# One-row bias matmuls against 128-row ones in a stack of four gated cross-attentions

## The chip, the cores and the metric

The kernel runs on one core of a Trainium2 chip. The metric is device time in microseconds of that core, as the median of several runs; lower is better. TensorE is called PE below, VectorE DVE, ScalarE ACT, GpSimd POOL, and SyncE, which here only issues transfers, SP.

## The reference

A residual stream x of 32 batches × 128 tokens × 128 features passes through four pairs of a gated cross-attention and a gated feed-forward layer, all in float32:

```python
x = x + tanh(g_xattn[i]) * xattn_i(layernorm(x), ctx)     # ctx: 32 x 77 x 128
x = x + tanh(g_ffn[i])   * ffn_i(layernorm(x))            # i = 0..3
```

The feed-forward layers are a soft mixture of 16 experts, a top-2 mixture of 8, a quantised gated layer and a switch layer of 8. The change touches the attentions only. Five vectors of 128 elements are added to the result of a projection in them:

```python
# xattn 0 (16 heads of 64):   out @ Wo   + bo
# xattn 1 (one head of 128):  v = ctx @ Wv + bv
# xattn 2 (16 heads of 8):    out @ Wout + bout
# xattn 3 (16 heads of 8):    V = ctx @ Wv + bv   and   out @ Wo + bo
```

## The kernel before

`bass_flamingo_gated_stack` first loads constants in a block of its own, and each sublayer then runs as a block with one instruction stream for each engine, ended by a barrier of all engines. Within the first block SP issues, one after the other, the first part of x, three weights of the first attention, the rest of x, `wo0` (L2319), and then the list `later` (L2321), whose first four entries are bias rows; ACT issues the list `small` (L2353), which holds the first bias row; POOL builds identity, mask and constant tiles by memset (from L2325). The first attention's block starts when all of that block's streams have ended.

Each attention works on one batch at a time: 32 batches, in 8 turns of 4 lanes, each lane with its own buffers and two banks of PSUM. The function `staggered` interleaves the lanes: a lane's work is cut into numbered places, the lanes run a quarter of the places apart, and every engine goes through the places in that fixed order. So each engine's instruction order is written out by the program, and an instruction that waits holds up everything behind it on its engine.

PE works in place order: transposes of the inputs, projections, scores, transposes of the probabilities, the mix with v, and the output projection. Between PE's steps ACT copies PSUM to SBUF and takes exponentials, and DVE does masks, maxima, sums and the residual. A float32 matmul with a stationary tile is two instructions in the trace (x2 where the program has one call); a transpose is one. Every matmul instruction has a weight load of its own (PEld in the trace).

The five biases are added inside PSUM: after the projection's matmuls with `stop=False`, one more matmul with a contraction of one row adds the outer product of `ones_row` (a 1×128 tile of ones, stationary) and one row of `rows` (1×5×128). There is one for each batch and bias:

- attention 0, L287, behind eight output-projection matmuls (L286); the next on PE are another lane's scores (L253)
- attention 1, L832, behind the v projection (L831); next are another lane's scores (L837), its transposed probabilities (L841), inputs (L824, L825), and the mix with v (L845), which waits for ACT's copy at L872
- attention 2, L1297, behind the output projection (L1296); next are transposed probabilities (L1258 for the context, L1267 for the tokens themselves; L1267 waits for ACT's copy at L1333, which stands behind an exponential at L1327)
- attention 3, L1482 behind the v projection (L1481), followed by L1528, a transpose; and L1538 behind the output projection (L1537), followed by transposes at L1511

ACT waits for L832 (its copies L861, L862, L863) and for L1482; DVE's residual waits for L287, L1297 and L1538.

Of the kernel before, what the change touches and what calls it, by code (L numbers as in the profile page):

```python
# [22 lines left out]
B, S, D = 32, 128, 128  # L23
SC = 77
# [13 lines left out]
def semaphores(nc, own, phase, names):  # L38
    found = {n: nc.alloc_semaphore(name=f"{phase}_{n}") for n in names.split()}
    own += found.values()  # L40
    return Names(**found)
# [95 lines left out]
def l0_attention(nc, ctx, m, io):  # L137
# [18 lines left out]
    def nth(turn, lane):  # L156
        return turn * LANES + lane + 1
# [4 lines left out]
    with ExitStack() as mem:  # L162
# [22 lines left out]
        ps = [mem.enter_context(nc.psum_tensor(f"a0_ps{l}", [128, 2, 512], F32)) for l in range(LANES)]  # L185
# [11 lines left out]
        def _(pe):  # L197
            def first(t, l):

                return isinstance(t, int) and t == 0 and l == 0  # L200
# [80 lines left out]
            def project_o(t, l):  # L281
                if first(t, l):
                    pe.wait_ge(m.s_wo0, 16)
                pe.wait_ge(half[1].ot, nth(t, l))
                for j in range(HH):
                    pe.matmul(ps[l][:, 0, 0:D], out_t[l][:, j, :], m.wo0[:, j, :], start=(j == 0), stop=False)  # L286
                pe.matmul(ps[l][:, 0, 0:D], m.ones_row[:], m.rows[0:1, m.row_bo0, :], start=False, stop=True  # L287
                          ).then_inc(s.y_ps, 1)

            staggered(pe, TURNS, LANES, PLACES, {  # L290
# [497 lines left out]
def l1_attention(nc, ctx, m, io):  # L788
# [9 lines left out]
    def nth(turn, lane):  # L798
        return turn * LANES + lane + 1

    with ExitStack() as mem:
# [10 lines left out]
        ps = [mem.enter_context(nc.psum_tensor(f"a1_ps{l}", [128, 2, 512], F32)) for l in range(LANES)]  # L812
        block = mem.enter_context(nc.Block())

        @block.sync
        def _(sp):
            load_context(sp, io, s, lane, c_in, TURNS)

        @block.tensor
        def _(pe):  # L820
            def inputs(t, l):
                pe.wait_ge(s.xn, nth(t, l))
                pe.wait_ge(c_in[l], 16 * t + 16)
                pe.transpose(ps[l][:, 0, 0:S], lane[l].xn[:], m.ident[:])  # L824
                pe.transpose(ps[l][:, 0, S:S + SC], lane[l].c[:], m.ident[0:SC, 0:SC]).then_inc(s.xt_ps, 1)  # L825

            def project(t, l):
                pe.wait_ge(s.xt, nth(t, l))
                pe.matmul(ps[l][:, 1, 0:S], m.wq1[:], lane[l].xt[:], start=True, stop=True)
                pe.matmul(ps[l][:, 1, S:S + SC], m.wk1[:], lane[l].ct[:], start=True, stop=True)  # L830
                pe.matmul(ps[l][0:SC, 1, 256:256 + D], lane[l].ct[:], m.wv1[:], start=True, stop=False)  # L831
                pe.matmul(ps[l][0:SC, 1, 256:256 + D], m.ones_row[:, 0:SC], m.rows[0:1, m.row_bv1, :],  # L832
                          start=False, stop=True).then_inc(s.qkv_ps, 1)

            def scores(t, l):
                pe.wait_ge(s.qkv, nth(t, l))
                pe.matmul(ps[l][:, 0, 0:SC], lane[l].qt[:], lane[l].kt[:], start=True, stop=True).then_inc(s.s_ps, 1)  # L837

            def transpose_p(t, l):
                pe.wait_ge(s.p, nth(t, l))  # L840
                pe.transpose(ps[l][0:SC, 1, 0:S], lane[l].p[:], m.ident[:]).then_inc(s.pt_ps, 1)  # L841

            def mix_v(t, l):
                pe.wait_ge(s.pt, nth(t, l))
                pe.matmul(ps[l][:, 0, 0:D], lane[l].pt[:], lane[l].v[:], start=True, stop=True).then_inc(s.o_ps, 1)  # L845

            staggered(pe, TURNS, LANES, PLACES, {0: inputs, 2: project, 5: scores, 8: transpose_p, 10: mix_v})
# [312 lines left out]
def l2_attention(nc, ctx, m, io):  # L1160
# [13 lines left out]
    ROWS = HH * (HD + 1)  # L1174
# [8 lines left out]
    def nth(turn, lane):  # L1183
        return turn * LANES + lane + 1
# [6 lines left out]
    with ExitStack() as mem:  # L1191
# [12 lines left out]
        ps = [mem.enter_context(nc.psum_tensor(f"a2_ps{l}", [128, 2, 512], F32)) for l in range(LANES)]  # L1204
# [11 lines left out]
        def _(pe):  # L1216
# [77 lines left out]
            def project_o(t, l):  # L1294
                pe.wait_ge(s.at, nth(t, l))
                pe.matmul(ps[l][:, 1, 0:D], lane[l].ot[:], m.wout2[:], start=True, stop=False)  # L1296
                pe.matmul(ps[l][:, 1, 0:D], m.ones_row[:], m.rows[0:1, m.row_bout2, :], start=False, stop=True  # L1297
                          ).then_inc(s.y_ps, 1)

            staggered(pe, TURNS, LANES, PLACES, {  # L1300
# [127 lines left out]
def l3_attention(nc, ctx, m, io):  # L1428
# [6 lines left out]
    ROWS = HH * (HD + 1)  # L1435
# [8 lines left out]
    def nth(turn, lane):  # L1444
        return turn * LANES + lane + 1

    with ExitStack() as mem:
# [10 lines left out]
        ps = [mem.enter_context(nc.psum_tensor(f"a3_ps{l}", [128, 2, 512], F32)) for l in range(LANES)]  # L1458
# [11 lines left out]
        def _(pe):  # L1470
# [6 lines left out]
            def project(t, l):  # L1477
                pe.wait_ge(s.xt, nth(t, l))
                pe.matmul(ps[l][:, 1, 0:SC], m.wk3[:], lane[l].ct[:], start=True, stop=True).then_inc(s.k_ps, 1)
                pe.matmul(ps[l][:, 0, 0:S], m.wq3[:], lane[l].xt[:], start=True, stop=True)  # L1480
                pe.matmul(ps[l][0:SC, 0, S:S + D], lane[l].ct[:], m.wv3[:], start=True, stop=False)  # L1481
                pe.matmul(ps[l][0:SC, 0, S:S + D], m.ones_row[:, 0:SC], m.rows[0:1, m.row_bv3, :],  # L1482
                          start=False, stop=True).then_inc(s.qv_ps, 1)

            def scores(k):
# [49 lines left out]
            def project_o(t, l):  # L1535
                pe.wait_ge(s.at, nth(t, l))
                pe.matmul(ps[l][:, 1, 0:D], lane[l].ot[:], m.wo3[:], start=True, stop=False)  # L1537
                pe.matmul(ps[l][:, 1, 0:D], m.ones_row[:], m.rows[0:1, m.row_bo3, :], start=False, stop=True  # L1538
                          ).then_inc(s.y_ps, 1)

            staggered(pe, TURNS, LANES, PLACES, {
# [703 lines left out]
def bass_flamingo_gated_stack(nc, io, out):  # L2245
    with ExitStack() as ctx:
        def sb(name, shape, dt=F32):
            return ctx.enter_context(nc.sbuf_tensor(name, shape, dt))

        m = Shared()  # L2250
# [3 lines left out]
        m.causal = sb("causal", [S, SC + S], BF16)  # L2254
        m.first_row = sb("first_row", [128, 128], BF16)
        m.minus_half = sb("minus_half", [128, 16])
        m.ones_row = sb("ones_row", [1, 128])
        m.wait_pad = sb("wait_pad", [128, 1])
        m.zero = sb("zero", [128, 1])
        m.g_raw = sb("g_raw", [128, 8])  # L2260
# [1 line left out]
        m.mask = sb("mask", [128, B * SC], U8)  # L2262
        m.maskneg = sb("maskneg", [128, B * SC], BF16)
        ROWS = "bo0 bv1 bout2 bv3 bo3".split()
        m.rows = sb("rows", [1, len(ROWS), D])
        m.row_bo0, m.row_bv1, m.row_bout2, m.row_bv3, m.row_bo3 = range(5)
        m.gq = sb("gq", [128, 1])
        m.gk = sb("gk", [128, 1])
# [15 lines left out]
        setup = semaphores(nc, [], "setup", "zero ident identb causal misc tanh vec hm")  # L2284

        small = [(m.g_raw[:, 0:4], io["g_xattn"].partition_broadcast(128)),
                 (m.g_raw[:, 4:8], io["g_ffn"].partition_broadcast(128)),
                 (m.rows[0:1, 0, :], io["L0_xattn_bo"].unsqueeze(0))]
        later = []
        for i, n in enumerate(("L1_xattn_bv", "L2_xattn_bout", "L3_xattn_bv", "L3_xattn_bo")):  # L2290
            later.append((m.rows[0:1, i + 1, :], io[n].unsqueeze(0)))
        later += [(m.mask[:], io["mask_BxS2_bk0"].rearrange("b s -> (b s)").partition_broadcast(128)),
                  (m.bqk1[:, 0:1], io["L1_xattn_bq"].unsqueeze(1)), (m.bqk1[:, 1:2], io["L1_xattn_bk"].unsqueeze(1)),
                  (m.bqk3[:, 0:1], io["L3_xattn_bq"].unsqueeze(1)), (m.bqk3[:, 1:2], io["L3_xattn_bk"].unsqueeze(1)),
# [8 lines left out]
        with ExitStack() as mem0:  # L2303
# [3 lines left out]
            with nc.Block() as block:  # L2307
# [15 lines left out]
                @block.gpsimd  # L2323
                def _(pool):
                    pool.memset(m.ident[:], 0.0).then_inc(setup.zero, 1)  # L2325
                    pool.memset(m.causal[:], 0.0).then_inc(setup.zero, 1)
                    pool.memset(m.minus_half[:], -0.5)
                    pool.memset(m.ones_row[:], 1.0)
                    pool.memset(m.first_row[:], 0.0).then_inc(setup.zero, 1)
                    pool.memset(m.headmask[:], 1.0).then_inc(setup.zero, 1)  # L2330
                    pool.wait_ge(setup.zero, 4)
                    pool.memset(m.first_row[0:1, :], 1.0).then_inc(setup.misc, 1)
                    pool.wait_ge(setup.misc, 1)

                    pool.affine_select(m.ident[:], m.ident[:], [[-1, 128]], ALU.not_equal, 1.0, 0, 1).then_inc(setup.ident, 1)

                    pool.affine_select(m.causal[:, SC:SC + S], m.causal[:, SC:SC + S], [[-1, S]], ALU.is_ge, NEG, 0, 1).then_inc(setup.causal, 1)

                    for quad in range(4):
                        if quad:  # L2340
                            pool.wait_ge(setup.hm, 2 * quad)
                        part = m.headmask[32 * quad:32 * quad + 32, :]
                        pool.affine_select(part, part, [[-8, 4]], ALU.is_ge, 0.0, 0, 1).then_inc(setup.hm, 1)
                        pool.wait_ge(setup.hm, 2 * quad + 1)
                        pool.affine_select(part, part, [[8, 4]], ALU.is_ge, 0.0, 7, -1).then_inc(setup.hm, 1)
                    pool.wait_ge(setup.hm, 8)
                    pool.wait_ge(setup.ident, 1)
                    pool.tensor_copy(m.identb[:], m.ident[:]).then_inc(setup.identb, 1)
# [55 lines left out]
```

## Time and profile before

| | us |
|---|---|
| median of 3 runs | 3172.69 |
| lowest and highest of them | 3170.16, 3172.82 |
| time of the profiled execution | 3160.7 |
| its span, first to last instruction | 3159.0 |
| PE busy | 2751.2 (87%) |
| DVE busy | 1821.6 (58%) |
| ACT busy | 1433.0 (45%) |
| POOL busy | 415.7 (13%) |
| mean granted clock of PE | 0.901 |

The profile is of one execution, which was 12 us below the median of the runs shown. A busy PE is not a PE at its peak: matmuls overlap, and their ends are modelled, so durations of matmuls add up to more than the time they take, and the distance between the starts of two matmuls tells more than the duration of one. The granted clock is a share of 2.4 GHz.

### The profile page before, as it was taken

The numbers are of one execution on the slowest core, as the hardware profiler recorded it, in microseconds if no ns is written. First come the engines' busy times: TensorE is split into PE (matmuls) and PEld (weight loads), VectorE is DVE, ScalarE is ACT, GpSimd is POOL, SyncE is SP. The second block draws the span as 40 slices with busy tenths as digits, with TensorE's granted clock in tenths as the row PEclk, the third lists the DMA queues.
The fourth block names the chain that finished last, engine by engine and source line by source line (L and its number), as shares of the span: only waits on it lengthen the run. The fifth ranks groups of instructions, "written<-read, shape, count | busy, mean of one in ns | idle before, by whom it ended". The sixth has DMA issues, their size and how long they took to land. (4 is left out here: it accounts for less than half of the span.)

```text
span 3159.0 us, 47963 instructions
## 1 busy us (share of the span) xinstructions
PE 2751.2 (87%) x17486; PEld 2105.6 (67%) x17486; DVE 1821.6 (58%) x4940; ACT 1433.0 (45%) x2946; POOL 415.7 (13%) x447
## 2 busy tenths in 40 slices
PE   6999997789899988899999989999997549999652
PEld 3777775577777777775666568888886216888532
DVE  4999997445545544445556546656554974555401
ACT  3666664455545555343233234544443543444120
POOL 3433342000000000010000010000000110000233
PEclk9999999899999999858999979999998557999676
DMA  2000000100000000100000000000000010000022
GB/s 71 4 2 2 2 2 24 66 0 0 0 0 0 0 0 0 46 10 1 1 1 0 8 8 3 2 2 2 2 2 1 0 44 23 4 4 3 31 63 67
DMA packets 40677, 39.70 MB, mean 13 GB/s; under 512 B 5765, under 2 KB 34570, under 8 KB 39946
## 3 DMA queue, kind: packets, MB, share of 16 engines
q1 hardware_dynamic: 33000, 25.67, 2.6%
q10 hardware_dynamic: 5538, 8.68, 0.9%
q0 software_dynamic: 2048, 4.20, 0.5%
q8 instruction: 49, 0.80, 0.1%
q14 instruction: 42, 0.34, 0.0%
HBM read 30.15 MB, written 8.39 MB: 12 GB/s over the span
## 5 line engine op out<-in xcount | busy, mean ns | idle before, releaser
L133 POOL TENSOR_TENSOR a_rstd<-a_var,minus_half 128x1 f32<-128x1 f32 x128 | 70.4, 550 | 1346.4 <-DVE a_var L101 1346.4
L1398 DVE TENSOR_REDUCE a_mx<-a_ps 128x4 f32<-128x820 f32 x128 | 129.2, 1010 | 174.5 <-PE a_ps L1245 174.5
L133 POOL TENSOR_TENSOR f_rstd<-f_var,minus_half 128x1 f32<-128x1 f32 (+1 forms) x136 | 79.0, 598 | 1041.7 <-DVE f_var L115 816.5
L751 DVE SCALAR_TENSOR_TENSOR f_hh<-f_ps,f_bu,f_hg 128x256 f32<-128x256 f32 x256 | 111.4, 479 | 166.4 <-ACT f_hg L635 166.4
L635 ACT ACTIVATE f_hg<-f_ps,f_bg 128x256 f32<-128x256 f32 x256 | 106.8, 470 | 207.0 <-PE f_ps L577 206.9
L1277 PE MATMUL a_ps<-a_ptc,a_vc 77*72 77x128 f32 x1024 | 199.5, 276 | 1.3 <-ACT a_ptx L1340 1.3
L1279 PE MATMUL a_ps<-a_ptx,a_vx 128*72 128x128 f32 x1024 | 197.5, 274 | 0.0
L1045 ACT ACTIVATE f_silu<-f_up 128x512 f32<-128x512 f32 x128 | 76.4, 597 | 237.8 <-PE f_up L993 237.7
L1121 DVE TENSOR_TENSOR f_hid<-f_silu,f_up 128x512 f32<-128x512 f32 x128 | 87.9, 688 | 117.0 <-ACT f_silu L1045 110.3
L586 PE MATMUL f_ps<-f_hh,f_wd 128*128 128x256 f32 x512 | 133.1, 383 | 16.3 <-DVE f_hh L751 16.3
L992 PE MATMUL f_up<-f_xt,f1w_w 128*128 128x512 f32 x256 | 136.1, 614 | 8.6 <-DVE f_hid L1121 8.4
L1327 ACT ACTIVATE a_p<-a_p 128x820 f32<-128x820 f32 x128 | 114.0, 891 | 62.2 <-DVE a_p L1400 62.2
L1002 PEld LDWEIGHTS f_y<-f1w_w,f_hid 128*128 128x128 f32 x1024 | 123.2, 192 | 27.3 <-issue 27.3
L577 PE MATMUL f_ps<-f_sl_all,f_wg 128*128 128x256 f32 x512 | 133.1, 383 | 5.8 <-ACT f_t_all L631 5.8
L1277 PEld LDWEIGHTS a_ps<-a_ptc,a_vc 77*72 77x72 f32 x1024 | 129.0, 144 | 12.4 <-issue 10.6
L993 PE MATMUL f_up<-f_xt,f1w_w 128*128 128x512 f32 x256 | 133.5, 604 | 0.0
L1400 DVE TENSOR_TENSOR a_p<-a_ps,a_mx 128x820 f32<-128x820 f32 x128 | 129.5, 1012 | 4.4
L577 PE MATMUL f_ps<-f_sl_all,f_wu 128*128 128x256 f32 x512 | 131.5, 379 | 0.0
L1279 PEld LDWEIGHTS a_ps<-a_ptx,a_vx 128*72 128x72 f32 x1024 | 130.5, 144 | 0.0
L1245 PE MATMUL a_ps<-a_km,a_qt 32*128 32x154 f32 (+1 forms) x1024 | 128.8, 369 | 0.0
L1520 PE MATMUL a_ps<-a_pt,a_v 77*72 77x128 f32 x1024 | 125.6, 278 | 1.8 <-ACT a_pt L1572 1.8
L1002 PE MATMUL f_y<-f1w_w,f_hid 128*128 128x128 f32 x1024 | 123.4, 275 | 0.0
(401 smaller groups left out, 6774.6 us busy)
## 6 DMA issues: line engine op xcount, KB each, us to landing
a_c<-in_ctx SPq DMA_DIRECT2D x128, 38.5 KB
f1w_w<-in_L_ffn_W ACTq DMA_DIRECT2D x3, 1024.0 KB, 8.4
f_wg<-in_L_ffn_Wg SPq DMA_DIRECT2D x1, 2048.0 KB, 9.0
f_wu<-in_L_ffn_Wu SPq DMA_DIRECT2D x1, 2048.0 KB, 13.5
f3w_w<-in_L_ffn_w ACTq DMA_DIRECT2D x1, 2048.0 KB, 8.6
f_rows_in<-f_zeros SPq DMA_DIRECT2D x4, 512.0 KB, 4.0
f_rows<-f_rows_in SPq DMA_DIRECT2D x8, 256.0 KB, 5.3
f_rows_out<-f_rows SPq DMA_DIRECT2D x8, 256.0 KB, 2.3
```

What stands on the lines that cost most here:

```text
L133: pool.tensor_tensor(out, in_, m.minus_half[0:in_.shape[0], 0:n], ALU.pow).then_inc(done, 1)
L577: mm = pe.matmul(out[:, c, :], w[:, e, 128 * c:128 * c + 128], rhs, start=True, stop=True)
L586: mm = pe.matmul(eo_ps[k], wd[:, e, c, :], hh[k][:, c, :], start=(c == 0), stop=(c == 1))
L992: pe.matmul(up[:, 2 * k, :], w1[:, e, c, :], xt[parity][:], start=True, stop=True)
L993: pe.matmul(up[:, 2 * k + 1, :], w2[:, e, c, :], xt[parity][:], start=True, stop=True).then_inc(s.up_ps, 1)
L1002: mm = pe.matmul(yps[:, e % 2, D * l:D * l + D], hid[(e * FC + c) % NH][:, S * l:S * l + S], w3[:, e, c, :], start=(c == 0), stop=(c == FC ...
L1245: mm = pe.matmul(out[qq][:, :, part], lane[l].qt[row, :], lane[l].km[row, 2 * (u % 2):2 * (u % 2) + 2, part], start=False, stop=last)
L1277: pe.matmul(ps[l][0:ROWS, 0, 0:S], lane[l].vc[:, k, ROWS * a:ROWS * a + ROWS], lane[l].ptc[:, i, :], start=(i == 0), stop=False)
L1279: mm = pe.matmul(ps[l][0:ROWS, 0, 0:S], lane[l].vx[:, k, ROWS * a:ROWS * a + ROWS], lane[l].ptx[:, i, :], start=False, stop=(i == HH - 1))
L1398: dve.tensor_reduce(mx, scores, AX.X, ALU.max).then_inc(unit[u].s_max, 1)
L1400: dve.tensor_tensor(lane[l].p[:, 4 * u:4 * u + 4, :].rearrange("p (b j) n -> p b j n", j=2), scores, mx.unsqueeze(3).broadcast_to([S, 2, 2 ...
L1520: mm = pe.matmul(ps[l][0:ROWS, 0, 0:S], lane[l].v[:, k, ROWS * i:ROWS * i + ROWS], lane[l].pt[:, i, :], start=(i == 0), stop=(i == HH - 1))
```

## The change

The tiles `ones_row` and `rows` grow from one partition to 128. `ones_row` is set to zero on all partitions and then to one on partition 0, which takes one more memset and one more wait on POOL. Each bias is loaded to all 128 partitions from the same 128 numbers in memory. The five matmuls then contract over 128 rows, of which 127 of the stationary tile are zeros. The number of instructions on PE, their columns and their order are the same.

```diff
@@ attention 0 (attentions 2 and 3: the same edit at L1297 and L1538)
-                pe.matmul(ps[l][:, 0, 0:D], m.ones_row[:], m.rows[0:1, m.row_bo0, :], start=False, stop=True
+                pe.matmul(ps[l][:, 0, 0:D], m.ones_row[:], m.rows[:, m.row_bo0, :], start=False, stop=True
                           ).then_inc(s.y_ps, 1)
...
@@ attention 1 (attention 3: the same edit at L1482)
-                pe.matmul(ps[l][0:SC, 1, 256:256 + D], m.ones_row[:, 0:SC], m.rows[0:1, m.row_bv1, :],
+                pe.matmul(ps[l][0:SC, 1, 256:256 + D], m.ones_row[:, 0:SC], m.rows[:, m.row_bv1, :],
                           start=False, stop=True).then_inc(s.qkv_ps, 1)
...
-        m.ones_row = sb("ones_row", [1, 128])
+        m.ones_row = sb("ones_row", [128, 128])
...
-        m.rows = sb("rows", [1, len(ROWS), D])
+        m.rows = sb("rows", [128, len(ROWS), D])
...
-                 (m.rows[0:1, 0, :], io["L0_xattn_bo"].unsqueeze(0))]
+                 (m.rows[:, 0, :], io["L0_xattn_bo"].partition_broadcast(128))]
         later = []
         for i, n in enumerate(("L1_xattn_bv", "L2_xattn_bout", "L3_xattn_bv", "L3_xattn_bo")):
-            later.append((m.rows[0:1, i + 1, :], io[n].unsqueeze(0)))
+            later.append((m.rows[:, i + 1, :], io[n].partition_broadcast(128)))
...
-                    pool.memset(m.ones_row[:], 1.0)
+                    pool.memset(m.ones_row[:], 0.0).then_inc(setup.zero, 1)
                     pool.memset(m.first_row[:], 0.0).then_inc(setup.zero, 1)
                     pool.memset(m.headmask[:], 1.0).then_inc(setup.zero, 1)
-                    pool.wait_ge(setup.zero, 4)
+                    pool.wait_ge(setup.zero, 5)
+                    pool.memset(m.ones_row[0:1, :], 1.0)
                     pool.memset(m.first_row[0:1, :], 1.0).then_inc(setup.misc, 1)
```

## Rows read from the trace of the kernel before

**Rows 1.** Stretches: length; PE, PEld, DVE, ACT, POOL busy (count); clock; DMA; GB/s.

```profile
90.00:520.00 430.00, 427.82 (x3141) 314.32 (x3139) 399.86 (x666) 292.29 (x388) 176.77 (x83) 1.00 0.01 2
1325.00:1430.00 105.00, 104.84 (x408) 79.62 (x407) 52.33 (x274) 46.02 (x219) 14.81 (x27) 0.50 0.03 10
...
2650.00:2920.00 270.00, 270.00 (x2080) 217.44 (x2079) 149.71 (x406) 128.31 (x298) 14.81 (x27) 1.00 0.01 4
...
2620.00:2637.00 17.00, 16.51 (x64) 10.74 (x62) 6.99 (x18) 5.02 (x10) 1.10 (x2) 0.50 0.01 3
```

**Rows 2.** Groups of weight loads by form, attention 0: busy, mean ns.

```profile
L286 PEld LDWEIGHTS a_ps<-wo,a_kn 128*128 128x128 f32 x448 | 54.3, 192 | 15.0 <-issue 14.1 <-ACT a_kn L344 0.9
...
L287 PEld LDWEIGHTS a_ps<-rows,ones_row 1*128 1x128 f32 x56 | 8.2, 183 | 3.4
```

**Rows 3.** Timeline of PE, attention 0: start, length, line, rows*columns, count.

```profile
150.22 0.28 PE L286 MATMUL a_ps<-wo,a_kn 128*128 128x128 f32 x1
150.42 0.48 PE L287 MATMUL a_ps<-rows,ones_row 1*128 1x128 f32 x2
150.84 1.32 PE L253 MATMUL a_ps<-a_km,a_qt 128*128 128x154 f32 x8
151.99 1.04 PE L267 MATMUL a_ps<-ident,a_p 128*77 128x128 f32 x8
...
156.81 1.22 PE L253 MATMUL a_ps<-a_km,a_qt 128*128 128x154 f32 x8
157.87 1.03 PE L267 MATMUL a_ps<-ident,a_p 128*77 128x128 f32 x8
```

**Rows 4.** Timeline of PE, attention 1, five groups one after another.

```profile
1330.42 0.63 PE L831 MATMUL a_ps<-wv,a_ct 128*77 128x128 f32 x2
1330.98 0.70 PE L832 MATMUL a_ps<-rows,ones_row 1*77 1x128 f32 x2
1331.62 0.71 PE L837 MATMUL a_ps<-a_kt,a_qt 128*128 128x77 f32 x2
1332.12 0.42 PE L841 MATMUL a_ps<-ident,a_p 128*77 128x128 f32 x1
1332.34 0.42 PE L824 MATMUL a_ps<-ident,a_xn 128*128 128x128 f32 x1
```

**Rows 5.** Timeline of ACT in the same stretch of attention 1.

```profile
1332.20 0.25 ACT L863 COPY a_v<-a_ps 77x128 f32<-77x128 f32 x1
1332.58 0.26 ACT L872 COPY a_pt<-a_ps 77x128 f32<-77x128 f32 x1
```

**Rows 6.** Timeline of all engines, attention 2, around a bias matmul.

```profile
2011.04 0.89 ACT L1327 ACTIVATE a_p<-a_p 128x820 f32<-128x820 f32 x1 [1.58 <-DVE a_p L1400]
...
2011.46 0.48 PE L1297 MATMUL a_ps<-rows,ones_row 1*128 1x128 f32 x2
2011.83 0.99 ACT L1333 COPY a_ptc<-a_ps 77x1024 f32<-77x1024 f32 x1
...
2012.87 1.09 PE L1267 MATMUL a_ps<-ident,a_p 128*128 128x128 f32 x8
```

**Rows 7.** Timeline of PE, attention 3: the bias matmul of v and its neighbours.

```profile
2753.86 0.38 PE L1481 MATMUL a_ps<-wv,a_ct 128*77 128x128 f32 x2
2754.18 0.44 PE L1482 MATMUL a_ps<-rows,ones_row 1*77 1x128 f32 x2
2754.55 0.28 PE L1528 MATMUL a_ps<-ident,a_ou 72*128 72x72 f32 x1
```

**Rows 8.** Timeline of the first block: transfers issued on SP, then DVE's start.

```profile
12.32 1.01 SPq L2321 DMA_DIRECT2D rows<-in_L_xattn_bv  x1
13.37 0.22 SPq L2321 DMA_DIRECT2D rows<-in_L_xattn_bout  x1
...
16.52 0.43 SPq L2321 DMA_DIRECT2D wq<-in_L_xattn_Wq  x1
...
21.70 0.06 DVE L372 MEMSET a_gain<- 128x2 f32 x1 [10.33 <-PEq L2307]
```

More of the change, by code:

```diff
@@ L1296, in project_o @@
                 pe.matmul(ps[l][:, 1, 0:D], lane[l].ot[:], m.wout2[:], start=True, stop=False)
-                pe.matmul(ps[l][:, 1, 0:D], m.ones_row[:], m.rows[0:1, m.row_bout2, :], start=False, stop=True
+                pe.matmul(ps[l][:, 1, 0:D], m.ones_row[:], m.rows[:, m.row_bout2, :], start=False, stop=True
                           ).then_inc(s.y_ps, 1)
@@ L1481, in project @@
                 pe.matmul(ps[l][0:SC, 0, S:S + D], lane[l].ct[:], m.wv3[:], start=True, stop=False)
-                pe.matmul(ps[l][0:SC, 0, S:S + D], m.ones_row[:, 0:SC], m.rows[0:1, m.row_bv3, :],
+                pe.matmul(ps[l][0:SC, 0, S:S + D], m.ones_row[:, 0:SC], m.rows[:, m.row_bv3, :],
                           start=False, stop=True).then_inc(s.qv_ps, 1)
@@ L1537, in project_o @@
                 pe.matmul(ps[l][:, 1, 0:D], lane[l].ot[:], m.wo3[:], start=True, stop=False)
-                pe.matmul(ps[l][:, 1, 0:D], m.ones_row[:], m.rows[0:1, m.row_bo3, :], start=False, stop=True
+                pe.matmul(ps[l][:, 1, 0:D], m.ones_row[:], m.rows[:, m.row_bo3, :], start=False, stop=True
                           ).then_inc(s.y_ps, 1)
```

## The prediction

> **What bounds the kernel now.** I read the page first (which engines are busy), then the busy time by stretch, then the timeline of PE around each of the five bias matmuls, and last the timelines of ACT and DVE, to see who waits for whom there.
>
> The stretches [rows 1] show PE busy for practically the whole of the attentions: 427.82 of 430 us in attention 0, 104.84 of 105 in attention 1, 270 of 270 in attention 3. In attention 0 DVE is close behind (399.86 of 430); elsewhere DVE and ACT are half idle. So where PE's own order is the limit, time taken out of PE is time taken out of the kernel. A busy share does not say that the array streams, though. For that, the starts must be compared.
>
> In attention 0 a pass of 154 columns among its like takes (157.87 - 156.81) / 8 = 0.133 us from start to start, so one of 128 columns about 0.11 [rows 3]. At the lower clock, in attention 1, a 128-column pass takes 1332.34 - 1332.12 = 0.22 [rows 4]. These are the paces of a stream in which the next weights load behind the running pass. Around the bias matmul the pace is lost, before it, within it and after it. That is the whole subject of the prediction.
>
> **The change, attention 0.** The last output-projection pass takes 150.42 - 150.22 = 0.20 in place of 0.11 until the first bias pass starts. The two bias passes take 150.84 - 150.42 = 0.42 in place of 0.22. The eight score passes behind them take 151.99 - 150.84 = 1.15, where the same eight in an undisturbed place take 1.06 [rows 3]. That is 0.09 + 0.20 + 0.09 = 0.38 us for each batch. Nothing in shape or columns explains it: the rows before and behind are 128 columns too, and accumulate into the same bank. What differs is the form 1\*128 among forms 128\*128, so I read it as PE running empty when the row count of the tile changes, and starting anew behind it, twice. With 128 rows on both sides both restarts should go, and the bias passes stream like L286. I count 31 of 32 batches, since the last has nothing behind it: 31 x 0.38 = 11.8 us. DVE's cover: it is idle for 30 of 430 us, and with 112 matmul instructions in a batch, of 3141 in the stretch, that is 1.07 us in each batch's 15.3; a batch needs to shrink by 0.38, so it fits. Bounds: 0 (DVE has no usable slack) to 12.2 (all 32).
>
> **Attention 1**, at the lower clock: L831's pair 0.56 in place of 0.44, L832's 0.64 in place of 0.44, L837's 0.50 in place of 0.44 or less, as it moves only 77 columns (down to 0.22 + 0.13 = 0.35) [rows 4]. Raw saving 0.38 to 0.47. Part of it can be lost behind ACT: the mix with v (L845) waits for the copy L872, which waits for L841 on PE, but also stands behind ACT's copy L863. Now there are 1332.58 - 1332.20 = 0.38 us between their starts, while L863 itself lasts 0.25 [rows 5], so L872 can come at least 0.13 us nearer. What PE gains ahead of L832's end moves ACT as a whole and is not touched by this. I take 0.41, for 31 batches 12.7 us. Bounds: 0.12 x 31 = 3.7 (only what lies ahead of L832 counts) to 0.47 x 32 = 15.0.
>
> **Attention 2.** The saving by the pattern of attention 0 is about 0.35 (what follows moves 128 columns, not 154). But behind the bias matmul PE transposes for L1267, and L1267 starts at 2012.87, when ACT's copy L1333 (2011.83 + 0.99 = 2012.82) has just ended. That copy could not start sooner, because ACT was in an exponential from 2011.04 to 2011.93 less some overlap, which had waited for DVE's L1400 [rows 6]. Nothing in this chain waits for the bias matmul. PE would reach L1267 0.35 us sooner and wait there. So I cost this edit's gain at nothing: the work that takes the saving is the chain scores, DVE, exponential, copy. Bounds: 0 to 0.35 x 31 = 10.9.
>
> **Attention 3** has two. For v: L1481's pair takes 0.32 in place of 0.22, L1482's 0.37 in place of 0.22 [rows 7], and the follower loses something as in attention 0, with 72 columns about half, 0.05: together 0.30. The output bias repeats attention 0's pattern with 128 columns behind, 0.35. No wait for ACT or DVE ends late in this stretch, and PE is busy for all of it [rows 1]. 31 x 0.65 = 20.1 us. Bounds: half of it, 10, if a wait for ACT or DVE takes over, to 32 x 0.68 = 21.8.
>
> **The start.** Four rows of `later` become transfers to 128 partitions. A one-row transfer occupies SP's issue for 0.22 us, one of 128 partitions and the same 64 KB that a broadcast writes (L2321, `wq`) for 0.43; DVE's first instruction of attention 0 comes behind SP's last issue, at 21.70 [rows 8]. So 4 x 0.21 = +0.8 us on the path. Bounds: 0 to 4 x (1.01 - 0.22) = 3.2, with the first bias row's issue as the dear case. What is queued behind on SP are the loads of weights for later attentions, with hundreds of us in hand, and the first context loads, which move with the start. The first bias row on ACT's queue, POOL's larger memset, its one more memset and wait: nothing, as both engines are ready while SP still issues; DVE sat idle for 10.33 us before its start [rows 8]. If that cover were gone they would cost a few tenths of a us.
>
> **Sum.** -11.8 - 12.7 - 0 - 20.1 + 0.8 = -43.8 us. The profiled execution took 3160.7 us, which makes 3116.9. The median of the runs is 3172.7, 12 us above the profiled execution, for which no row has a reason; I take the same difference off it: 3128.9, so 3129.
>
> **A rule against it.** A 1-row weight load lasts 183 ns, a 128-row one 192 [rows 2]: a 1-row tile is no cheaper to load than a full one. The Trainium skill, "TensorE: Matmul & The Clock Gate", section "LDWEIGHTS (loading the stationary operand)", says that a load's time goes by its columns, not by its rows. The trace agrees. If cost went by columns alone, the change would give nothing and the sum would be +0.8 us; the starts speak against that.
>
> **The rivals.**
>
> *No change* (columns alone set the cost, and the lost pace belongs to something that stays, such as the change of line or bank). For it: the loads above. Against it: two 128-column passes in one bank stream everywhere else. 3172.7 + 0.8 = 3173.5.
>
> *All four attentions gain.* PE's wait for L1333 would have to end sooner too. Against it: the exponential ahead of it. 3129 - 10.9 = 3118.
>
> *Attention 0 is held by DVE*, whose 93% leaves little room: 3129 + 11.8 = 3141.
>
> *The clock rises in attention 1.* It ran at 1.2 GHz (0.50) although PE was busy throughout, while attentions 0 and 3 ran at 2.4 GHz [rows 1]; so it isn't the busy share that decided, and a stage with fuller rows and no restarts could get the higher level. A batch, 15 instructions on PE of 408 in 105 us, takes 3.86 us now and 3.45 by the forecast. At the higher clock its PE work halves to 1.7, and ACT's share is 46.02 x 15 / 408 = 1.7; with the waits between the two I take the middle, 2.6. That is 31 x 0.85 = 26 us more: 3103. Against it: the clock stayed low through all 32 batches.
>
> By the Trainium skill, "TensorE: Matmul & The Clock Gate", Part 1, sustained PE activity releases the throttle; the trace shows a stretch of 105 us of busy PE in which it was not released.
>
> *Slower: the clock falls in attention 3.* Its order on PE moves against ACT and DVE, and longer waits could take it to 1.2 GHz, at which its first part runs. There PE did 64 instructions in 17 us, 3.8 per us, against 2080 in 270, 7.7 per us [rows 1]. Every us of work then takes two. It decides when more than 44 us of that work falls to the lower clock; all of it would cost 270 us in place of the gain of 20.1: 3128.9 + 20.1 + 270 = 3419. Against it: less waiting, not more, follows from the change.
>
> **Chances and range.** Forecast 0.66 (own range 3119 to 3139, from the bounds of its terms and the unexplained difference between executions); all four 0.06; held by DVE 0.08; clock rises 0.12; no change 0.05; slower 0.03. A difference of 0.2%, 6 us, is about what a measurement of this kernel can tell from no change. Faster by more: 0.66 + 0.06 + 0.08 + 0.12 = 0.92; within: 0.05; slower: 0.03. The range takes in the clock case and the DVE case with some margin: 3101 to 3148.
>
> **What the profile after would show.** Starts 0.11 us apart through L286, L287 and L253, and through L1481, L1482, L1528; the idle time of the weight loads of these lines put down to "issue" gone. First to last bias matmul: attention 0 about 12 us shorter, attention 3 about 20, attention 1 about 13, attention 2 the same, with a longer wait of L1267 for L1333. DVE's first instruction of attention 0 near 22.5. The granted clock still 0.50 in attention 1. Wrong it would be if the pace beside the bias matmuls stays at 0.20, if attention 0 keeps its length with DVE near 100%, or if the clock of a stage changes.

## The result and the profile after

The changed kernel takes 3096.4 us (median of four runs, 3093.5 to 3099.7), against 3172.7 before: a ratio of 0.977, with a 95% interval from 0.975 to 0.978. The forecast was 3129, from 3101 to 3148. The direction was right; the gain, 76 us, is 33 us larger than forecast, and 4.6 us beyond the low end.

Its profiled execution took 3095.7 us with a span of 3094.0, which is 65 us under that of before. The rest of the 76 us is the 12 us by which the profiled execution of before lay under its median. Its executions differ by as much: in three later sittings their medians were 3164.8, 3166.8 and 3167.7, slow runs of over 3200 us left out, and single ones took 3155 us at a mean granted clock of 0.904 and 3173 at 0.897. Where the 65 us went is read from the first and the last bias matmul of each attention, in the profile grouped by the tile `ones_row`: median and extreme durations of the instructions, then the start of the first and of the last. Before:

```profile
L287 PE MATMUL a_ps<-rows,ones_row x64: 270/372/577, 73.7 to 540.4; 1*128 1x128 f32 x64
...
L832 PE MATMUL a_ps<-rows,ones_row x64: 412/452/493, 1314.6 to 1435.9; 1*77 1x128 f32 x64
...
L1297 PE MATMUL a_ps<-rows,ones_row x64: 269/321/373, 1885.4 to 2429.5; 1*128 1x128 f32 x64
...
L1482 PE MATMUL a_ps<-rows,ones_row x64: 267/329/492, 2609.8 to 2924.5; 1*77 1x128 f32 x64
...
L1538 PE MATMUL a_ps<-rows,ones_row x64: 269/372/578, 2646.2 to 2952.9; 1*128 1x128 f32 x64
```

And after:

```profile
L287 PE MATMUL a_ps<-rows,ones_row x64: 275/275/421, 78.8 to 536.8; 128*128 128x128 f32 x64
...
L832 PE MATMUL a_ps<-rows,ones_row x64: 272/273/418, 1312.0 to 1391.1; 128*77 128x128 f32 x64
...
L1297 PE MATMUL a_ps<-rows,ones_row x64: 275/275/275, 1837.9 to 2382.0; 128*128 128x128 f32 x64
...
L1482 PE MATMUL a_ps<-rows,ones_row x64: 272/273/421, 2562.5 to 2860.1; 128*77 128x128 f32 x64
...
L1538 PE MATMUL a_ps<-rows,ones_row x64: 275/275/422, 2597.8 to 2887.7; 128*128 128x128 f32 x64
```

Compare the same event in both. Its shift is what has been gained up to there: -3.6 us at the last bias of attention 0 (536.8 against 540.4), -2.6 at the first of attention 1, **-44.8 at its last** (1391.1 against 1435.9), -47.5 at the first and at the last of attention 2, -65.2 at the last of attention 3. So 42 of the 65 us were won inside attention 1 and 3 more behind its last bias, 18 in attention 3, nothing in attention 2, and 3 to 4 in attention 0 with the start. L832's median says why attention 1 stands out: 273 ns is the duration that L1482, of the same form, has in attention 3, at the high clock; before it was 452.

PE by stretches after (length; busy time and count of PE, PEld, DVE, ACT, POOL; clock; DMA share; GB/s), to be held against [rows 1]; the last two are attention 1 before and behind the change of its clock:

```profile
90.00:520.00 430.00, 425.82 (x3218) 316.94 (x3213) 409.57 (x684) 298.44 (x395) 178.67 (x84) 1.00 0.01 2
...
2650.00:2860.00 210.00, 210.00 (x1720) 177.79 (x1718) 122.49 (x333) 106.28 (x247) 12.11 (x22) 1.00 0.01 4
...
2572.00:2590.00 18.00, 17.50 (x71) 12.03 (x68) 7.99 (x20) 5.02 (x10) 1.10 (x2) 0.50 0.01 3
...
1309.00:1322.70 13.70, 9.35 (x42) 7.94 (x41) 4.08 (x24) 5.89 (x23) 1.99 (x4) 0.50 0.74 241
1322.70:1394.00 71.30, 60.82 (x437) 49.30 (x436) 53.86 (x286) 44.26 (x233) 15.06 (x28) 1.00 0.05 14
```

Attention 1 starts at 1.2 GHz, as before. But 13.7 us later the granted clock goes to 2.4 GHz and stays there to its end. PE does 437 instructions in 71 us, where it did 408 in 105 [rows 1], and it is no longer busy for all of the time.

The restarts are gone where they were predicted to go. The timeline of PE after, attention 0 (start, length, line):

```profile
91.95 1.95 PE L286 MATMUL a_ps<-wo,a_kn 128*128 128x128 f32 x16
93.74 0.39 PE L287 MATMUL a_ps<-rows,ones_row 128*128 128x128 f32 x2
93.96 1.22 PE L253 MATMUL a_ps<-a_km,a_qt 128*128 128x154 f32 x8
95.02 1.04 PE L267 MATMUL a_ps<-ident,a_p 128*77 128x128 f32 x8
```

The 16 passes of L286 take (93.74 - 91.95) / 16 = 0.112 us each, the two bias passes 93.96 - 93.74 = 0.22 in place of 0.42 [rows 3], and the eight score passes behind them 1.06 in place of 1.15: an undisturbed stream. In attention 3, behind the v projection:

```profile
2661.77 0.38 PE L1481 MATMUL a_ps<-wv,a_ct 128*77 128x128 f32 x2
2661.99 0.38 PE L1482 MATMUL a_ps<-rows,ones_row 128*77 128x128 f32 x2
2662.20 0.23 PE L1528 MATMUL a_ps<-ident,a_ou 72*128 72x72 f32 x1
```

0.22 and 0.21, where they were 0.32 and 0.37 [rows 7]. In attention 1, at the high clock, in brackets the idle time ahead of an instruction and what ended it:

```profile
1341.40 0.49 PE L845 MATMUL a_ps<-a_v,a_pt 77*128 77x128 f32 x2 [0.33 <-ACT a_pt L872]
1341.73 0.45 PE L829 MATMUL a_ps<-a_xt,wq 128*128 128x128 f32 x2
1342.01 0.34 PE L830 MATMUL a_ps<-a_ct,wk 128*128 128x77 f32 x2
1342.19 0.39 PE L831 MATMUL a_ps<-wv,a_ct 128*77 128x128 f32 x2
1342.41 0.38 PE L832 MATMUL a_ps<-rows,ones_row 128*77 128x128 f32 x2
1342.63 0.34 PE L837 MATMUL a_ps<-a_kt,a_qt 128*128 128x77 f32 x2
...
1343.78 0.49 PE L845 MATMUL a_ps<-a_v,a_pt 77*128 77x128 f32 x2 [0.23 <-ACT a_pt L872]
```

From one mix (L845) to the next are 1343.78 - 1341.40 = 2.38 us. The batch took 3.87 before. Half of that would be 1.94. PE now waits: from 1330 to 1385 us, some 23 batches, 17 times for ACT's copy L872 (4.8 us in all) and 5 times for DVE's L891 (1.8 us). ACT in its turn waited 23 times for L832, so it is the order of the steps that holds PE there, and not ACT's load (44.26 of 71.30 us).

Attention 2, all engines around a bias matmul, against [rows 6]:

```profile
1963.63 0.89 ACT L1327 ACTIVATE a_p<-a_p 128x820 f32<-128x820 f32 x1 [1.58 <-DVE a_p L1400]
...
1963.96 0.39 PE L1297 MATMUL a_ps<-rows,ones_row 128*128 128x128 f32 x2
...
1964.42 0.99 ACT L1333 COPY a_ptc<-a_ps 77x1024 f32<-77x1024 f32 x1
...
1965.47 1.09 PE L1267 MATMUL a_ps<-ident,a_p 128*128 128x128 f32 x8 [0.25 <-ACT a_ptc L1333]
```

L1267 still starts when L1333 ends (1964.42 + 0.99 = 1965.41). The restart has become PE's wait for it, and the distance from batch to batch is 18.00 us in both kernels.

The start (transfers issued on SP, then DVE), against [rows 8]:

```profile
3.86 9.47 SPq L2319 DMA_DIRECT2D wo<-in_L_xattn_Wo  x1
13.37 1.76 SPq L2321 DMA_DIRECT2D rows<-in_L_xattn_bv  x1
15.18 0.43 SPq L2321 DMA_DIRECT2D rows<-in_L_xattn_bout  x1
...
24.16 0.06 DVE L372 MEMSET a_gain<- 128x2 f32 x1 [11.71 <-PEq L2307]
```

DVE's first instruction of attention 0 comes 2.5 us later than before (24.16 against 21.70), not 0.8.

### The profile page after: what moved, and what is told of

Its sections match the earlier page's. It is cut to its first block and busy times, and to the rows that moved or that the text cites. A ratio compares the mean times of both kernels' runs of the same rounds, so it can differ in the third digit from the quotient of the medians.

```text
span 3094.0 us, 47964 instructions
## 1 busy us (share of the span) xinstructions
PE 2661.3 (86%) x17486; PEld 2060.8 (67%) x17486; DVE 1819.3 (59%) x4940; ACT 1429.1 (46%) x2946; POOL 416.1 (13%) x448
```

## The experiments

Two theories were tried against each other. By **theory A**, a stream with no restarts is what lets the clock rise in attention 1. By **theory B**, the restarts cost only their own time, and the clock rises because the bias passes now fill all 128 rows of the array. Only the edits against the changed kernel are shown.

**1. Attention 1 alone.** The other four sites go back to one row.

```diff
-  ... m.ones_row[:], m.rows[:, m.row_bo0, :]          # L287; the same at L1297, L1482, L1538
+  ... m.ones_row[0:1, :], m.rows[0:1, m.row_bo0, :]
```

> Only attention 1 has the 128-row bias matmul, the other four sites contract over one row again; the transfers of the changed kernel stay. Attention 1, first to last bias matmul, was 121.1 us before and 79.2 after, and the changed kernel starts 2.5 us later. If attention 1 and its clock give their share independently of the rest: 3172.6 - 42 - 1 (its tail) + 2.5 = 3132 us, attentions 0, 2 and 3 with the batch distances of before (15.34, 18.00, 10.01 us). If the higher clock in attention 1 came from what runs ahead of it (the other attentions and their phase), it stays at 0.50 and the time is 3172.6 - 13 + 2.5 = 3162 us.

Its eleven runs spread from 3125 to 3348 us, with a median of 3156.1. The six under 3160 have a median of 3131.0, ratio 0.990 (0.987 to 0.993), close to the 3132 that was expected with the rise. The profiled execution took 3283.1 us, with attention 3 at the low clock from 2620 to 2900. With such a spread the total carries little weight. The trace of attention 1 can be read all the same: distance from batch to batch 2.38 us, 0.50 for 13.7 us, then 1.00, as in the changed kernel. Attention 0 is back at 15.34 us. So attention 1's own bias is enough for its clock.

**2. 77 rows at all five sites.** The stationary tile is a row of ones over 76 rows of zeros.

```diff
-  ... m.ones_row[:, 0:SC], m.rows[:, m.row_bv1, :]    # L832; the same at the other four
+  ... m.ones_row[0:77, 0:SC], m.rows[0:77, m.row_bv1, :]
```

> All five bias matmuls contract over 77 rows (one row of ones over 76 of zeros) in place of 128. Forms with 77 rows stream behind 128-row ones elsewhere in the trace, so the restarts should be gone here too. Theory A (attention 1's clock rose because PE no longer ran empty beside the bias matmul): clock 1.00 in most of attention 1, batch distance 2.38 us, 3096 us as in the changed kernel. Theory B (it rose because more rows of the array are filled in each pass, zeros or not): clock 0.50 in all of attention 1, batch distance about 3.45 us, 3096 + 31 x 1.07 - 5 (its cold start is in both) = 3124 to 3130 us. Theory C (what goes away needs all 128 rows): starts 0.20 us apart again beside the bias, 3172 us.

3125.0 us (3120.9 to 3129.3), ratio 0.986 (0.983 to 0.989). The bias matmuls, by tile:

```profile
L287 PE MATMUL a_ps<-rows,ones_row x64: 273/275/421, 78.8 to 536.8; 77*128 77x128 f32 x64
...
L832 PE MATMUL a_ps<-rows,ones_row x64: 417/417/418, 1311.8 to 1417.6; 77*77 77x128 f32 x64
...
L1538 PE MATMUL a_ps<-rows,ones_row x64: 273/275/421, 2630.9 to 2920.6; 77*128 77x128 f32 x64
```

Attention 0 is that of the changed kernel to the tenth of a us: no restarts. In attention 1 the restarts are gone too (the batch takes 3.40 us in place of 3.87), but L832 lasts 417 ns: the clock stays at 0.50 to the end. With that, this run is almost the kernel that was forecast, and at 3125 almost its time. Against theory A in its simple form: without restarts, the clock did not rise.

**3. 64 rows at all five sites.** The same edit with `0:64`.

> All five bias matmuls contract over 64 rows. If any form smaller than the full array makes PE run empty on both sides, the starts beside the bias are 0.20 us apart as before and the time is that of before plus the later start, 3175 us, with attention 1 at 0.50. If only one row (or a tile of 32 rows) does, it is as with 77 rows: 3096 to 3130 us.

3168.0 us, ratio 1.000 (0.999 to 1.001). All distances are those of before (15.34, 3.88, 18.00, 10.01). PE in attention 0:

```profile
92.01 1.95 PE L286 MATMUL a_ps<-wo,a_kn 128*128 128x128 f32 x16
93.89 0.48 PE L287 MATMUL a_ps<-rows,ones_row 64*128 64x128 f32 x2
94.30 1.32 PE L253 MATMUL a_ps<-a_km,a_qt 128*128 128x154 f32 x8
95.45 0.82 PE L267 MATMUL a_ps<-ident,a_p 128*77 128x128 f32 x6
```

0.41 us from L287 to L253 and 1.15 for the eight scores, as with one row. So the cost does not grow with the rows that are left out: 1 and 64 rows cost the same, 77 nothing, with a step somewhere between 64 and 77. The Trainium skill, "TensorEngine Tiling (Array Packing)", section "Tiling Modes" ("Key Properties"), says that to change the tiling mode drains the engine; its modes have 32, 64 or 128 rows. If a matmul runs in the smallest mode that holds its rows, 1 and 64 rows fall in other modes than 128, and 77 falls in that of 128. These runs agree; the mode itself stands in no trace.

**4. The start.** One-row transfers as before; DVE zeroes `rows` ahead of them.

```diff
-  (m.rows[:, 0, :], io["L0_xattn_bo"].partition_broadcast(128))   # the other four too
+  (m.rows[0:1, 0, :], io["L0_xattn_bo"].unsqueeze(0))
...
+                    dve.memset(m.rows[:], 0.0).then_inc(setup.rows, 1)
```

> The changed kernel with the five bias rows loaded to one partition each, as before, into a tile that DVE has set to zero on all partitions ahead of it (zeros times zeros add nothing). If the five broadcasts cost the later start (DVE's first instruction of attention 0 at 24.16 us against 21.70), it is back near 21.7 and the time 2.4 us under the changed kernel, 3094 us. If the later start is hidden behind other loads, 3096 us.

The first input transpose of attention 0 comes at 24.3 us in place of 26.4, so the 2 us are there to be had, but 3100.4 us (3095.3 to 3103.8) is no gain, and the span is 3093.6 against 3094.0. Of 2 us nothing is left that these runs can tell from zero.

**5. No bias in attention 1.** The matmul at L832 is left out; this kernel's output lacks attention 1's v bias.

```diff
-                pe.matmul(ps[l][0:SC, 1, 256:256 + D], lane[l].ct[:], m.wv1[:], start=True, stop=False)
-                pe.matmul(ps[l][0:SC, 1, 256:256 + D], m.ones_row[:, 0:SC], m.rows[:, m.row_bv1, :],
-                          start=False, stop=True).then_inc(s.qkv_ps, 1)
+                pe.matmul(ps[l][0:SC, 1, 256:256 + D], lane[l].ct[:], m.wv1[:], start=True, stop=True
+                          ).then_inc(s.qkv_ps, 1)
```

> The changed kernel without attention 1's bias matmul (the bias bv of attention 1 is left out of the result); all else as changed. So nothing makes PE run empty there, and there is less work, but also fewer filled rows. Theory A (no restarts is what raised the clock): clock 1.00 in attention 1 as in the changed kernel, batch distance 2.38 us or less, 3094 to 3096 us. Theory B (filled rows raised it): clock 0.50 in all of attention 1; batch distance 3.40 as with 77 rows less two passes of 0.21, about 2.97, so 3125 - 13 = 3112 us: slower for having less to do.

3093.4 us (3087.4 to 3101.1), ratio 0.978 (0.974 to 0.981). Attention 1 by stretches:

```profile
1310.00:1329.50 19.50, 16.08 (x69) 13.78 (x70) 9.10 (x48) 10.39 (x46) 3.28 (x6) 0.50 0.53 174
1330.60:1336.00 5.40, 4.28 (x32) 3.31 (x30) 3.96 (x21) 3.71 (x19) 1.10 (x2) 1.00 0.05 15
1338.00:1346.00 8.00, 7.75 (x36) 6.79 (x36) 4.92 (x26) 4.69 (x24) 1.15 (x3) 0.50 0.03 10
1348.50:1394.00 45.50, 37.74 (x251) 28.56 (x251) 34.15 (x188) 30.68 (x155) 9.87 (x18) 1.00 0.05 14
```

The clock rose, fell back once and rose again: a rise with no bias passes at all, against theory B in its simple form. What the bias itself costs can't be read from the total (3093 against 3096), since the two rows at 0.50 add up to 27.5 us of attention 1, where the changed kernel spent 13.7 us at that clock.

**6. One row, then zeros.** Attention 1's one-row bias with its restarts, followed by two full matmuls over a tile of zeros into the same sum.

```diff
-  ... m.ones_row[:, 0:SC], m.rows[:, m.row_bv1, :], start=False, stop=True)
+  ... m.ones_row[0:1, 0:SC], m.rows[0:1, m.row_bv1, :], start=False, stop=False)
+  ... m.zeros[:, 0:SC], m.rows[:, m.row_bv1, :], start=False, stop=False)
+  ... m.zeros[:, 0:SC], m.rows[:, m.row_bv1, :], start=False, stop=True)
```

> The changed kernel with attention 1's bias matmul over one row again, restarts included, and behind it two more 128-row matmuls whose stationary tile is all zeros, which add nothing to the sum. Theory A (restarts keep the clock low): clock 0.50, batch distance 3.87 + 4 x 0.21 = 4.7 us, 3096 + 31 x 2.3 = 3165 us. Theory B (filled rows, of whatever content, raise it): clock 1.00 in most of attention 1 in spite of the restarts; batch distance between 2.38 and 2.9, 3096 to 3112 us, far faster than one row alone although it does four passes more for each batch.

3125.2 us (3115.0 to 3129.7), ratio 0.987 (0.983 to 0.990):

```profile
1312.00:1364.00 52.00, 50.03 (x207) 39.81 (x208) 19.37 (x102) 19.36 (x92) 5.48 (x10) 0.50 0.12 33
1366.00:1420.00 54.00, 44.98 (x330) 35.96 (x328) 33.19 (x174) 26.14 (x140) 9.33 (x17) 1.00 0.04 12
```

The clock rose with the restarts in place, so they don't forbid it (against theory A). It rose 58 us into the attention, late, so theory B's time was missed as well. More matmuls per batch, and still 40 us less than theory A expected, and 10 less than with one row alone (run 10): the zeros paid for themselves by the clock.

**7. Attention 2 with one row.**

```diff
-  ... m.ones_row[:], m.rows[:, m.row_bout2, :]        # L1297
+  ... m.ones_row[0:1, :], m.rows[0:1, m.row_bout2, :]
```

> The changed kernel with attention 2's bias matmul over one row again. If its restarts are covered by the chain scores, DVE, exponential, copy, as the prediction has it: batch distance 18.00 us and 3096 us, as changed. If they were paid for: 31 x 0.35 = 11 us more, 3107 us, batch distance 18.35.

3092.7 us (3091.1 to 3099.5), ratio 0.978 (0.975 to 0.981): no loss. The restart is back and is covered:

```profile
1961.78 0.39 PE L1296 MATMUL a_ps<-wout,a_ot 128*128 128x128 f32 x2
1962.10 0.48 PE L1297 MATMUL a_ps<-rows,ones_row 1*128 1x128 f32 x2
1962.47 0.99 ACT L1333 COPY a_ptc<-a_ps 77x1024 f32<-77x1024 f32 x1
1963.52 1.09 PE L1267 MATMUL a_ps<-ident,a_p 128*128 128x128 f32 x8
```

L1267 again starts just behind L1333's end (1963.46).

**8. Filled starts.** Twelve matmuls of the identity at the head of attentions 1, 2 and 3.

```diff
+            for _ in range(12):
+                pe.matmul(ps[0][:, 1, 0:128], m.ident[:], m.ident[:], start=True, stop=True)
```

> The changed kernel with twelve 128-row float32 matmuls of the identity by itself at the head of attentions 1, 2 and 3, written to a bank that is overwritten later, in the time in which PE waits for the first inputs. If these waits are what takes the clock down at the start of the attentions (13.7 us at 0.50 in attention 1, 47.8 at the start of attention 2, 40 at the start of attention 3) and the first batches then keep it up: 5 to 30 us under the changed kernel, 3066 to 3091 us. If the first batches are too sparse to keep it, or end on ACT and DVE: 3096 us.

3100.4 us (3094.5 to 3101.2), ratio 0.979 (0.976 to 0.982): no gain. Attention 1's clock rises after 10.2 us in place of 13.7; that is worth too little to be seen in the total.

**9 and 10. Attention 1's rows alone, downwards.** The other four sites keep 128 rows; L832 gets 77, or one.

```diff
-  ... m.ones_row[:, 0:SC], m.rows[:, m.row_bv1, :]    # L832
+  ... m.ones_row[0:77, 0:SC], m.rows[0:77, m.row_bv1, :]     # 9; in 10: 0:1
```

> Attention 1's bias has 77 rows; the other four sites keep the 128 rows of the changed kernel. Theory (attention 1's rise to 2.4 GHz is the whole of what the prediction missed): attention 1 stays at 0.50 for all of its length with a batch distance of 3.40, as with 77 rows everywhere, and the time is 3125 (3119 to 3131). Rival (the other four sites' fuller rows made the difference between 77 and 128, for instance by the state in which attention 1 starts): the clock rises in attention 1, and the time is 3096.

> Attention 1's bias has one row again; the other four sites keep 128. Theory: attention 1 is that of the kernel before, 121 us from first to last bias matmul at 0.50 where the changed kernel has 79; 3096 + 42 = 3138 (3132 to 3144). Rival (the clock rises in attention 1 whatever its own bias, because of the attentions around it): about 3100.

With 77 rows 3125.8 us (3122.3 to 3127.3), ratio 0.988 (0.986 to 0.990); with one row 3135.2 (3133.9 to 3140.9), ratio 0.991 (0.989 to 0.992). Both times are those of the theory, not of the rival. Attention 1 by stretch with 77 rows:

```profile
1309.30:1421.00 111.70, 104.99 (x472) 93.80 (x470) 58.00 (x303) 52.23 (x255) 16.45 (x30) 0.50 0.11 33
```

And with one row, practically the row of before [rows 1]:

```profile
1320.00:1425.00 105.00, 104.84 (x407) 79.62 (x407) 51.99 (x270) 45.87 (x218) 14.81 (x27) 0.50 0.03 10
```

This splits attention 1's part in two by the medians. From one row to 77, the restarts: 3135.2 - 3125.8 = 9 us. From 77 rows to 128, nothing but 51 more rows of zeros in one matmul of each batch: 3125.8 - 3096.4 = **29 us**, and in the trace the clock. The changed kernel was timed in another sitting, so the lengths from the first to the last bias matmul of attention 1 are the firmer measure: 121.5, 107.4 and 79.1 us, that is 14 for the restarts and 28 for the clock. The clock of attention 1 is no accident of one execution: the mean granted clock of the whole kernel is 0.917 or 0.918 in all four runs of the changed kernel, and 0.900 to 0.902 in all eight of runs 9 and 10.

## Why the prediction was wrong

**The step that failed** is the one that took attention 1's clock as staying at 0.50, and gave its rise a chance of 0.12 with the words "Against it: the clock stayed low through all 32 batches". The term of attention 1 was to be -12.7 us; it measured -42. The forecast of that term without the clock was fair: the run with 77 rows has a batch of 3.40 us (3.45 forecast) and 107.4 us from first to last bias matmul, 14 under before. The other 28 are the clock's. The rival's own arithmetic came near: a batch of 2.6 us and 2.38 measured; 26 us more than the forecast, and 28 measured. Part of that is luck: 2.6 was only the middle between two bounds, and what the batch was shorter by was partly lost again in the first 13.7 us, at 0.50, which the rival did not count.

The argument against the rise was weak where it looked firm. That the clock had stayed low through 32 batches spoke of those 32 batches, whose passes were the very thing that the change altered. The trace had already shown that a busy PE was not what decided. By the Trainium skill, "TensorE: Matmul & The Clock Gate", Part 1, activity of PE releases the throttle; the trace of run 9 shows 105 us of busy PE out of 112, without restarts, at 0.50, and that of the changed kernel the rise after 9 us of busy PE out of 14. A busy PE alone was not followed by a rise here.

What decides it stays open. Seen from the runs: restarts without more filled rows, low (before; 64 rows; run 10). No restarts, 77 rows, low (runs 2 and 9). No restarts, 128 rows, high (the changed kernel, runs 1, 4, 7 and 8). No restarts, no bias, mostly high (run 5). Restarts, but four more full passes a batch, high late (run 6). So neither theory holds in its simple form: neither the restarts nor the rows of the bias decide alone. What the runs that rose have in common was not tried by itself, and no cause is claimed beyond the edit that moved the clock.

**The range** failed with it. Its low end was the clock case's 3103 less a margin of 2, although that case's batch time was a middle between 1.7 and 3.45 us. A case that is let into the range needs its own bounds there.

**The restarts**, the mechanism on which the sum rests, are shown: one row and 64 restart, 77 and 128 do not, and the paces beside the bias matmul are the predicted 0.11. The prediction's wording was too wide, though: it read PE as running empty "when the row count of the tile changes", and 77 rows among 128 are such a change without a restart. The rival by which columns alone set the cost has fallen. One sign came out otherwise: from 90 to 520 us the idle time ahead of the weight loads went from 3.4 us to 0.0 at L287 and from 3.4 to 0.2 at L253, but the part of L286's put down to "issue" stayed (14.1 us before, 14.6 after), so that part was not the restart's. Sizes, by term:

- *Attention 0*: 0.38 us a batch was forecast, 15.34 - 14.95 = 0.39 measured. The total, -11.8, came out as -8.7 from first to last bias matmul. Only 28 distances shrank; the last three, where the lanes run out, grew from 36.8 to 39.1 us together. There the granted clock was 0.50 from 520.6 to 523.9 and from 530.9 to 537.5 us, where the trace of before has 1.00 from 510.0 to 537.7. That need not come from the change: run 3, with the restarts, has 0.50 from 520.2 to 523.4 too, and its last three distances took 42.4 us. Against run 3 attention 0 is 472.3 - 458.0 = 14 us shorter. DVE did not hold it, at 409.57 of 430 us.
- *Attention 2*: nothing, as forecast, and by the cover that was named. Run 7 shows it from the other side.
- *Attention 3*: 0.65 us a batch forecast, 10.01 - 9.43 = 0.58 measured, -17 us in place of -20.1.
- *The start*: +2.5 us in place of +0.8, within its bounds of 3.2. The three later rows cost 0.43 us each as estimated, but the first one took 1.76 us in place of 1.01, and `wo0`'s issue ahead of it 9.47 us in place of 8.42, which no step had. The first bias matmul of attention 0 comes another 2.6 us later than that; since runs 7 and 9, with the same start, have it at 76.8 and 77.1, that part isn't a fixed cost of the change. Run 4 shows that the 2 us don't matter for the total.

Run 2 is the case without the clock's rise. Against the runs of the kernel before that were taken beside it (3166.8) its gain is 41.8 us, where 43.8 were forecast; against the 3172.7 it is 47.6, and by the two traces 3159.0 - 3127.6 = 31. A trace is one execution, and these two differ in the clock outside attention 1 as well. In that of run 2 the clock falls at the end of attention 0 as in the changed kernel's, and in attention 3 it stays at 0.50 for 42.6 us from the first v bias on, against 30.6 before; from the first v bias to the last are 303.7 us there and 297.6 in the changed kernel's. So the sum without the rise was right to some 10 us, and these figures don't say more of it.

## What to carry to other kernels

Compare the starts of matmuls around any that has 64 rows or fewer among full ones: if the pace is lost on both sides, rows of zeros up to the full height cost PE nothing and give it back, unless PE waits for another engine a moment later (here 1 and 64 rows lost the pace, 77 and 128 did not). Where a stage of busy PE runs at the lower clock, price both levels as cases of like weight, each with bounds of its own, as a small change of the passes can move it from one to the other. And what the clock gave is measured against a twin that has the change but not the rise (here 77 rows), not against the kernel before.

## What the runs showed of the hardware

- A matmul (two passes) of 77 rows streams with those of 128; one of 64 rows does not, and costs the same as one of a single row: 0.39 us a batch in attention 0, and 3.87 - 3.40 = 0.47 us at 1.2 GHz in attention 1.
- 51 more rows of zeros in one matmul of each batch took the granted clock of attention 1 from 0.50 throughout to 1.00 after 13.7 us.
- A doubled clock shortened the batch from 3.40 (77 rows) to 2.38 us (128 rows), not to 1.70; PE was then idle for part of each batch, waiting for ACT or DVE (60.82 us busy of 71.30).
- One transfer to 128 partitions took SP 1.76 us to issue behind the large `wo0`, and the three after it 0.43 each.
